# Global attention in row blocks of 32 partitions, two heads side by side

## The diff under test

Each head now has a block of 32 partitions of its own in `ks` and `qs`: 8 dimensions in 4 rows each (maximum, high, low and high again, the masks being made by the host and one VectorE operation). Products for the exponentials and for the maxima take 32 rows; the two heads of a pair ("duo") lie in neighbouring blocks, the next duo in the other half. The rings are split: `ps_s`, two slots of two banks, for scores and outputs, and `ps_e`, three banks, for exponentials and turned maxima. One VectorE reduction covers 512 keys of two heads; one exponential covers 512 columns of one head. The value weights have 9 columns instead of 32 with zeros. The outputs are turned by a product with a selection matrix that also adds up the four column blocks, and GpSimd's spreading of the queries goes. Scores run 11 units ahead, a unit being 2 heads by 512 keys by 128 queries for the maxima, and 2 heads by 256 keys by 256 queries for the exponentials.

```diff
-HPG = 4
+HROWS = 32
+HPG = P // HROWS
 HGROUPS = GH // HPG
-HROWS = HPG * GD
-RING = 3
-GROUP = 4
-GROUPS = TILES // GROUP
-PSLOTS = 4
+COPIES = HROWS // GD
+DUOS = GH // 2
+CHUNK = TILES * P // BANK
+UNITS = OWNT * CHUNK
+LEAD = UNITS + 3
 TURN = 1
-LEAD = 7
-VCOL = 32
+SRING = 2
+ERING = 3
+PSLOTS = 6
+VCOL = GD + 1
+MLOW = HROWS // 2
...
+            qs = between.enter_context(nc.sbuf_tensor("qs", [P, HGROUPS, OWN], F32R))
+            low_rows = between.enter_context(nc.sbuf_tensor("low_rows", [P, 1], F32))
+            out_sel = between.enter_context(nc.sbuf_tensor("out_sel", [P, 2 * VCOL], F32))
+            ident_r = between.enter_context(nc.sbuf_tensor("ident_r", [P, P], F32R))
...
-KEY_PARTS = ((0, 0), (2, 0), (1, 1))
+KEY_PARTS = ((1, 0), (3, 0), (2, 1))
 
 
 def move_keys(sp, g, part, ks, ksplit, k_in):
 
     r, half = part
-    sp.dma_start(ks[r * HROWS:(r + 1) * HROWS, g, :].bitcast(F32),
-                 ksplit[half][g * HROWS:(g + 1) * HROWS].bitcast(F32)).then_inc(k_in[g], 16)
...
+    rows = slice(g * HPG * GD, (g + 1) * HPG * GD)
+    sp.dma_start(ks[r:P:COPIES, g, :].bitcast(F32), ksplit[half][rows].bitcast(F32)).then_inc(k_in[g], 16)
...
+            pool.memset(vs[:, :, :, GD:VCOL], 1.0).then_inc(g_const, 1)
+            pool.memset(ks[:].bitcast(F32), 1.0).then_inc(g_const, 1)
...
+    def rows_of(d, jj):
+
+        first = (d % 2) * half + jj * HROWS
+        return slice(first, first + HROWS)
+
+    def both_rows(d):
+
+        return slice((d % 2) * half, (d % 2 + 1) * half)
...
+        prob = sb("prob", [P, PSLOTS, 2 * OWN])
+        part = sb("part", [P, 2, OWNT, 2, CHUNK])
+        nmax = sb("nmax", [P, 2, OWNT, 2])
+        mcols = sb("mcols", [P, 2, OWNT, 2, HROWS], F32R)
...
+        ps_s = pb("ps_s", [P, SRING, 2, BANK])
+        ps_e = pb("ps_e", [P, ERING, BANK])
+        ps_o = pb("ps_o", [P, 2, OWN])
...
             def reduce_scores(u):
...
+                d, t, c = u // UNITS, u % UNITS // CHUNK, u % CHUNK
+                dve.wait_ge(p_max, u + 1)
+                dve.tensor_reduce(part[:, d % 2, t, :, c:c + 1], ps_s[:, SSLOT["scores", u] % SRING], AX.X,
+                                  ALU.max).then_inc(v_max, 1)
...
+                    dve.tensor_reduce(nmax[:, d % 2], part[:, d % 2], AX.X, ALU.max, negate=True).then_inc(v_nmax, 1)
+                    dve.wait_ge(v_nmax, d + 1)
+                    need(dve, p_maxt, d - 1)
+                    dve.tensor_copy(mcols[:, d % 2, :, :, 0], nmax[:, d % 2]).then_inc(v_mhi, 1)
+                    dve.wait_ge(v_mhi, d + 1)
+                    dve.tensor_tensor(mcols[:, d % 2, :, :, MLOW], nmax[:, d % 2], mcols[:, d % 2, :, :, 0].bitcast(F32),
                                       ALU.subtract).then_inc(v_mcols, 1)
...
+            def finish_heads(d):
+                dve.wait_ge(p_ot, d + 1)
+                need(dve, v_otok, d - 1)
+                o = ps_s[:, SSLOT["output", d] % SRING, 0, 0:OWNT * 2 * VCOL].rearrange("p (t j m) -> p t j m", t=OWNT, j=2)
+                dve.reciprocal(rden[:, d % 2], o[:, :, :, GD]).then_inc(v_rden, 1)
+                dve.wait_ge(v_rden, d + 1)
+                dve.tensor_tensor(otok[:, :, 2 * d * GD:2 * (d + 1) * GD].rearrange("p t (j m) -> p t j m", j=2),
+                                  o[:, :, :, 0:GD], rden[:, d % 2].unsqueeze(3).broadcast_to([P, OWNT, 2, GD]),
+                                  ALU.mult).then_inc(v_otok, 1)
+
+            dve.memset(ps_o[:], 0.0).then_inc(v_zeros, 1)
+            dve.memset(mcols[:].bitcast(F32), 0.0).then_inc(v_zeros, 1)
+            dve.wait_ge(v_zeros, 2)
...
+            def save_max(d):
+                act.wait_ge(p_maxt, d + 1)
+                act.activation(qs[both_rows(d), d // 2, :], ps_e[both_rows(d), ESLOT["maxima", d] % ERING, 0:OWN],
+                               ACT.Copy).then_inc(a_max, 1)
+
+            def exponentials(i):
+                act.wait_ge(p_exp, i + 1)
+                need(act, p_pv, i // 2 - PSLOTS // 2 + 1)
+                act.activation(prob[:, i % PSLOTS], ps_e[:, ESLOT["exp", i] % ERING], ACT.Exp,
+                               scale=GD ** -0.5).then_inc(a_exp, 1)
+
+            def save_o(d):
+                act.wait_ge(p_pv, UNITS * (d + 1))
+                need(act, p_ot, d - 1)
+                act.activation(oacc[:, d % 2], ps_o[:, d % 2], ACT.Copy).then_inc(a_oacc, 1)
 
             for w in range(-LEAD, TOTAL):
...
+                for jj in range(2):
+                    if w >= 0:
+                        exponentials(2 * w + jj)
+                if u % UNITS == TURN and UNITS <= u <= DUOS * UNITS + TURN:
+                    save_max(u // UNITS - 1)
+                if w % UNITS == 0 and w >= UNITS:
+                    save_o(w // UNITS - 1)
+                if w % UNITS == 2 and 0 <= w // UNITS < SHARES:
+
+                    cols = slice(w // UNITS * INNER, (w // UNITS + 1) * INNER)
+                    act.wait_ge(weights["w_in"][w // UNITS], 16)
...
+            def free_score_slot(user):
+                n = SSLOT[user]
+                if n >= SRING:
+                    what, at = SUSERS[n - SRING]
+                    pe.wait_ge(v_max if what == "scores" else v_otok, at + 1)
+                return n % SRING
+
+            def free_exp_slot(user):
+                n = ESLOT[user]
+                if n >= ERING:
+                    what, at = EUSERS[n - ERING]
+                    pe.wait_ge(a_exp if what == "exp" else a_max, at + 1)
+                return n % ERING
...
             def max_scores(u):
...
+                d, t, c = u // UNITS, u % UNITS // CHUNK, u % CHUNK
+                if u % (2 * UNITS) == 0:
+                    pe.wait_ge(k_in[d // 2], 16 * len(KEY_PARTS))
+                r = free_score_slot(("scores", u))
+                for jj in range(2):
+                    rows = rows_of(d, jj)
+                    last = pe.matmul(ps_s[:, r, jj, :], qs[rows, d // 2, t * P:(t + 1) * P],
+                                     ks[rows, d // 2, c * BANK:(c + 1) * BANK], start=True, stop=True)
+                last.then_inc(p_max, 1)
+
+            def turn_max(d):
+                pe.wait_ge(v_mcols, d + 1)
+                r = free_exp_slot(("maxima", d))
+                rows = both_rows(d)
+                pe.matmul(ps_e[:, r, 0:OWN], ident_r[rows, :], qs[rows, d // 2, :], start=True, stop=False,
+                          skip_group_check=True)
                 for t in range(OWNT):
-                    last = pe.matmul(ps_ring[3 * HROWS:, r, t * P:(t + 1) * P], mcols[:, h % 2, t, :].bitcast(F32), ident[:],
-                                     start=True, stop=True)
+                    last = pe.matmul(ps_e[rows, r, t * P:(t + 1) * P],
+                                     mcols[:, d % 2, t].rearrange("p j m -> p (j m)").bitcast(F32), ident[:], start=False,
+                                     stop=True, skip_group_check=True)
                 last.then_inc(p_maxt, 1)
...
+            def exp_scores(w, k):
+                d, tile = w // UNITS, w % UNITS * 2 + k
+                if w % UNITS == 0 and k == 0:
+                    pe.wait_ge(a_max, d + 1)
+                for jj in range(2):
+                    user = ("exp", 2 * w + jj)
+                    r = free_exp_slot(user) if k == 0 else ESLOT[user] % ERING
+                    rows = rows_of(d, jj)
+                    mm = pe.matmul(ps_e[:, r, k * OWN:(k + 1) * OWN], ks[rows, d // 2, tile * P:(tile + 1) * P],
+                                   qs[rows, d // 2, :], start=True, stop=True)
+                    if k == 1:
+                        mm.then_inc(p_exp, 1)
 
...
             def value_products(w):
...
+                d = w // UNITS
+                if w == 0:
+                    pe.wait_ge(v_zeros, 1)
+                if w % UNITS == 0:
+                    need(pe, a_oacc, d)
+                pe.wait_ge(a_exp, 2 * w + 2)
+                for jj in range(2):
+                    for k in range(2):
+                        group = (2 * jj + k) * HROWS
+                        last = pe.matmul(ps_o[group:group + VCOL, d % 2, :], vs[:, 2 * d + jj, w % UNITS * 2 + k, :],
+                                         prob[:, (2 * w + jj) % PSLOTS, k * OWN:(k + 1) * OWN], start=(w % UNITS == 0),
+                                         stop=(w % UNITS == UNITS - 1), skip_group_check=True)
                 last.then_inc(p_pv, 1)
...
+            def turn_o(d):
+                pe.wait_ge(a_oacc, d + 1)
+                r = free_score_slot(("output", d))
                 for t in range(OWNT):
-                    last = pe.transpose(ps_ring[:, r, t * P:(t + 1) * P], oacc[:, h % 2, t * P:(t + 1) * P], ident[:])
+                    last = pe.matmul(ps_s[:, r, 0, t * 2 * VCOL:(t + 1) * 2 * VCOL], oacc[:, d % 2, t * P:(t + 1) * P],
+                                     out_sel[:], start=True, stop=True)
                 last.then_inc(p_ot, 1)
 
             for w in range(-LEAD, TOTAL + 3):
```

(201 more changed lines are left out.)

68 lines of the change are left out of this document (15 added, 53 removed).

## What the kernel has to compute

```python
def _L0_attn_ref(x, Wv, Wk, Wq, Wo, bo):          # x: (1, 2048, 128), 16 heads of 8
    values = (x @ Wv).reshape(n, s, h, d)
    keys = (x @ Wk).reshape(n, s, h, d)
    queries = (x @ Wq).reshape(n, s, h, d)
    energy = jnp.einsum('nqhd,nkhd->nqkh', queries, keys)
    attention = jax.nn.softmax(energy / np.sqrt(d).astype(np.float32), axis=2)
    out = jnp.einsum('nqkh,nkhd->nqhd', attention, values)
    return out.reshape(n, s, e) @ Wo + bo

xn = _layernorm(x, axis=-1)
s = _L0_attn_ref(xn, ...)                         # the change is in here
g = _silu(_L0_ffn_ref(xn, ...))                   # 6 layers of windowed attention and a gated feed-forward
return x + s * g
```

## Baseline

| | |
|---|---|
| measured time, median of 3 | 598.77 us (598.5 to 602.96) |
| profiled execution, span of the slowest core (6) | 609.9 us; spans of the eight cores 589.4 to 609.9 |
| mean granted clock, cores 0, 1, 6, 7 | 0.920 to 0.923 |
| mean granted clock, cores 2, 3, 4, 5 | 0.959 to 0.965 |
| busy on core 6: TensorE, VectorE, ScalarE, GpSimd | 534.8 (88%), 479.4 (79%), 416.1 (68%), 286.9 (47%) us |
| exponentials: ScalarE, 64 of 1,024 columns | 65.4 us busy, 44.5 us idle before them, 44.3 of it for TensorE |
| row maxima: VectorE, 128 of 512 columns | 81.9 us busy, 31.9 us idle before them |

### Its profile

The page is one execution under the profiler, slowest core; times in us unless marked ns, Lnnn a source line. Parts: engine busy times, 40 slices in busy tenths (PEclk is TensorE's granted clock), DMA queues, the critical chain, the costliest instruction groups (busy, mean ns, idle before and its releaser), DMA issues. The chain is left out here.

```text
span 609.9 us, 14218 instructions; the slowest of 8 cores (589.4 to 609.9 us)
## 1 busy us (share of the span) xinstructions
PE 534.8 (88%) x5088; PEld 392.4 (64%) x5088; DVE 479.4 (79%) x1085; ACT 416.1 (68%) x795; POOL 286.9 (47%) x232
## 2 busy tenths in 40 slices
PE   0569599999999559999999997899999999999984
PEld 0245256556665337877788775677887777887773
DVE  5747276667662879999999878999999999898852
ACT  1752365555556157888889878687898888898773
POOL 9345130000000686647776438767665777544610
PEclk9986688888888679999999999999999999999997
DMA  4059730000000032232432530353222622141220
GB/s 116 0 123 174 246 112 1 1 2 1 2 1 0 1 94 67 64 92 71 105 77 77 146 89 2 105 147 102 72 71 71 178 71 70 44 123 49 72 71 9
DMA packets 24148, 44.47 MB, mean 73 GB/s; under 512 B 4752, under 2 KB 9248, under 8 KB 23696
## 3 DMA queue, kind: packets, MB, share of 16 engines
q1 hardware_dynamic: 22672, 41.89, 25.6%
q0 software_dynamic: 688, 1.41, 1.7%
q10 hardware_dynamic: 720, 0.26, 0.2%
HBM read 19.30 MB, written 0.13 MB: 32 GB/s over the span
## 5 line engine op out<-in xcount | busy, mean ns | idle before, releaser
L793 POOL TENSOR_TENSOR rotn<-rot,rnorm 128x512 f32<-128x512 f32 x82 | 84.8, 1044 | 82.1 <-ACT rnorm L1019 70.3
L467 DVE TENSOR_REDUCE part<-ps_ring 128x1 f32<-128x512 f32 x128 | 81.9, 685 | 31.9 <-PE ps_ring L548 31.2
L518 ACT ACTIVATE prob<-ps_exp 128x1024 f32<-128x1024 f32 x64 | 65.4, 1024 | 44.5 <-PE ps_exp L567 44.3
L776 POOL TENSOR_TENSOR tab<-rope_sb,scales 128x256 f32<-128x256 f32 x21 | 19.5, 927 | 118.0 <-POOLq L388 111.7
L789 POOL TENSOR_TENSOR rot<-rot 128x512 f32<-128x512 f32 x42 | 53.5, 1275 | 43.0 <-DVE rot L859 43.0
L548 PE MATMUL ps_ring<-ks,qs 128*128 128x512 f32 x128 | 55.4, 524 | 3.3 <-DMA ks<-w_lo 2.7
L991 ACT ACTIVATE kT<-turns 64x512 f32<-64x512 f32 x84 | 49.5, 589 | 9.7 <-PE turns L1098 8.6
L577 PE MATMUL ps_o<-prob,vs 128*32 128x256 f32 x512 | 47.7, 450 | 7.7 <-ACT prob L518 7.7
L1098 PE MATMUL turns<-ident,rotn 128*128 128x128 f32 x328 | 47.6, 278 | 6.1 <-POOL rotn L793 3.6
L1109 PE MATMUL qvp<-w_hi,x_hi 128*128 128x512 f32 x82 | 40.4, 493 | 13.3 <-issue 7.0
L784 POOL TENSOR_TENSOR rot<-rot 128x512 f32<-128x512 f32 x40 | 50.1, 1274 | 0.0
(11 more groups left out here) (159 smaller groups left out, 1310.2 us busy)
## 6 DMA issues: line engine op xcount, KB each, us to landing
vwin<-vtile SPq DMA_DIRECT2D x120, 128.0 KB, 2.4
w_raw<-in_lqkv SPq DMA_DIRECT2D x18, 512.0 KB, 4.5
vwin<-vtile SPq DMA_DIRECT2D x80, 64.0 KB, 2.0
wo_sb<-in_lwo SPq DMA_DIRECT2D x6, 512.0 KB, 7.3
w_sb<-in_lw SPq DMA_DIRECT2D x6, 384.0 KB, 8.0
ks<-w_hi SPq DMA_DIRECT2D x8, 256.0 KB, 4.6
w_sb<-in_lw SPq DMA_DIRECT2D x6, 192.0 KB, 8.0
xin<-in_x_all SPq DMA_DIRECT2D x4, 256.0 KB, 7.5
```

Source lines behind the costliest of these rows:

```text
L467: dve.tensor_reduce(part[:, h % 2, t, c + k:c + k + 1], ps_ring[:, n % RING, :], AX.X, ALU.max).then_inc(v_ring, 1)
L518: act.activation(prob[:, w % PSLOTS], ps_exp[:, w % 2], ACT.Exp, scale=GD ** -0.5).then_inc(a_exp, 1)
L793: pool.tensor_tensor(rotn[:, part, HEADS[h]], rot[:, part, HEADS[h]], rnorm[:, part, HEADS[h]].unsqueeze(2).broadcast_to([P, PAIRS, HD]), ...
```

## Expected

TensorE was taken to bound the global attention. Units falling from 1.95 to 1.45 us save 31 us over 62 units, fewer turns a few more, 36 in all, giving 563 us, range 548 to 588.

## On the chip

Run time went down by 5.2%.

| | before | after |
|---|---|---|
| median, us | 598.96 (598.5 to 602.96) | 571.93 (568.34 to 616.11) |
| ratio | | 0.9481, 95% interval 0.9429 to 0.9533 |
| spans of the eight cores in the profiled execution | 589.4 to 609.9 | 561.7 to 566.6 |
| granted clock from 80 to 140 us | 0.81 on cores 0, 1, 6, 7; 1.00 on cores 2 to 5 | 1.00 on all |

The ratio leaves out the executions after the change in which the cores of one die had a lower clock (571.93, 610.5 and 616.11 us; 568.34 and 569.59 remain), and the profiled execution of before, whose slowest core spans 609.9 us, is longer than any that was timed. The kernel became 5.2% faster, 31 us (598.96 x 0.0519).

A forecast was written before the change was run, and what follows sets the result against it.

The forecast's parts named there:

- 36 us forecast for the attention: Global attention: 31 us saved over 62 units plus a few more from half as many turns of maxima and outputs.
- what follows stayed, as predicted: Stages after the global attention: claimed to stay as they were, with no gain or loss.
- A unit of 1.45 us, saving 31 us over 62 units: Global attention, 1,024 exponential columns: 1.95 us of TensorE becomes 1.45, saving 0.5 us on each of 62 units.
- The two engine times under it: Per unit: VectorE's one-pass reduction of 1,024 columns somewhat under 1.29 us; ScalarE's two exponentials of 512 about 1.19.
- the 1.95 us of before: TensorE's time per unit on core 6 before: 0.64 us and 0.64 for score products, 0.66 for value products.
- some 5 us for fewer turns: Global attention: half as many turns of maxima and outputs save a few us beyond the 31, making 36.
- Three engines that wait on one another: Attention unit: TensorE about 1.3 us, VectorE 1.35, ScalarE 1.3; with three exponential banks they wait, giving 1.45.
- The longer lead hides behind the weight transfers: Start of the attention: scores running further ahead cost nothing, since ScalarE waits for weight transfers anyway.
- The other side: Attention: row blocks run serially or TensorE gets half its clock; unit about 2.1 us, kernel 608; slower given 0.08.

## Review

### Why the prediction was right

**The main cause.** The kernel became 31 us faster chiefly because the score products of four heads run side by side in blocks of 32 partitions. The time of the six score products of a unit (1,024 columns of exponentials) shows it. At full clock they take 0.43 us instead of 1.12, and two heads 11.7 us instead of 15.4 on a core at full clock before. With all products put into one block, nothing else about their number or size changed, the six took 2.00 us against 0.73 in four blocks, both at 1.2 GHz; the padded products of the kernel before took 2.00 us at that clock too. With two blocks at work it lay between, 1.15 us. The times of the two kernels made for this, 666.98 us with one block and 637.27 with the two heads of a pair in one, show less: both stayed at 1.2 GHz to the end of the stage.

The Trainium skill, "TensorE: Matmul & The Clock Gate", Part 3, "Packing small matmuls — row/col tiling", says that products in different row groups overlap, and gives a speedup of 3.07 for four of them with 512 columns. The traces agree in kind: a factor of 2.7 (2.00 / 0.73) for two products of 512 and four of 256 columns.

**The balance of the sum: 36 us forecast for the attention, 21 to 26 measured.** From the first score product to the last copy of outputs the stage took 137.0 to 138.1 us on the four cores at full clock before, and 111.7 to 117.1 on the eight cores after. On core 5, the slowest after the change, it went from 137.9 to 117.1 us, 21 less; it began 6.7 us earlier (43.62 to 36.96); and what follows stayed, as predicted (412.9 and 412.5 us). That makes the 28 us between the spans of this core, 594.4 and 566.6. The other 3 of the 31 us lie between the profiled and the timed executions; no trace shows where. So the total came close to the forecast partly by luck: the start, which the forecast had at nothing, made up for part of what the attention did not give.

**A unit of 1.45 us, saving 31 us over 62 units: right in the new size, partly by luck in the old.** Measured are 11.7 / 8 = 1.46 us. The two engine times under it held as well: 1.22 us for a reduction in one pass, forecast at under 1.29, and 2 x 0.597 = 1.19 for the exponentials, as forecast. But the 1.95 us of before left out the turns of maxima and outputs and came from a core granted 0.81; with the turns it was 17.7 / 8 = 2.21 us there, and 15.4 / 8 = 1.93 on the cores at full clock. The forecast then added some 5 us for fewer turns, although the measured 1.46 already holds them. At full clock throughout, eight pairs of heads save 8 x (15.4 - 11.7) = 30 us.

**Three engines that wait on one another: half right.** TensorE and ScalarE do, through the ring of exponential banks: between 75 and 160 us the trace of the changed kernel has ScalarE waiting 12.5 us for exponential products, and TensorE's weight loads 8.1 + 5.6 us for exponentials. VectorE was named as the third and is not: in that stretch nothing waits for its maxima, and with its maxima in two passes again the kernel took 568.21 us, as the changed one.

**The longer lead hides behind the weight transfers: true, but the wait behind which it hides was not harmless.** ScalarE still waited for weights, 1.7 to 6.3 us on the eight cores, so the lead cost nothing. But TensorE, idle in the meantime, was at half clock up to 70 to 77 us, where a unit takes 1.70 us (72.45 to 74.15) instead of about 1.25. With the split of the weights moved five units later both were gone, and the kernel took 559.8 us. The stage then took 107.5 to 108.3 us on all cores, 30 less than at full clock before: what the steady state promises, and still not 36.

**What the prediction did not see: the start.** The change also takes the clearing of value weights and query rows from GpSimd. While GpSimd wrote, VectorE's small operations in the layer norm of the first tokens stood still, 4.83 us for one that takes 0.17 otherwise; after the change the stage began 4.5 to 6.7 us earlier on every core. With as many columns written again it began 7.7 us later and the kernel took 574.08 us, 5 to 6 more; that is the most that this part can be of the 31 us.

**The other side, half the clock or blocks one after the other, 608 us:** neither decided. Half the clock came for the first part of the stage, as it had before the change (core 3, 45 to 53 and 66 to 70 us). Blocks one after the other came only where all products were put into one block, and there with half the clock to the end: 666.98 us, far more than that estimate.

### What to carry to other kernels

Where a product contracts over few rows, give each operand a block of partitions of its own and issue products of different blocks next to each other: four heads on a quarter of the array each beat one head on the full array padded with zeros, but products that share one block took as long here as the padded ones at the same clock (2.00 us for six), and TensorE did not leave half its clock. When one engine's share of a tuned stage falls, look for the wait that was covered until then, here a transfer of weights early in the stage, and move the work that needs it away from where it idles TensorE. And look at what a rewrite takes off GpSimd: its long writes can hold VectorE.

### What the runs showed of the hardware

- TensorE counted as busy for 170 of 170 us and was granted 0.50 (1.2 GHz) throughout, in the kernel with all score products in one block; with the two heads of a pair in one block likewise, 60 of 60 us. The same instructions spread over four blocks had the full clock from 70 to 77 us on, depending on the core. So a TensorE that counts as busy without a gap can stay at the lower level. What decides it was not separated here.
- In the profiled execution of before four cores, 0 and 1 on one die and 6 and 7 on the other, were granted 0.81 for the whole middle of the stage, between the two levels, and the other four 1.00, with the same program; their spans were 608.8 to 609.9 us against 589.4 to 594.4. In the profiled execution after the change all eight had 1.00 from 80 to 140 us; one execution of each does not show that the change brought this. Why these four was not looked into.
- GpSimd's writes do not hold every VectorE operation. In the trace of before, while GpSimd wrote from 15.28 to 18.79 us, a reciprocal of 128x4 at 15.89 took its usual 0.17 us and a reduction at 16.67 its 0.69, but the scaling of 128x4 elements at 17.39 took 1.43, up to the end of the write (18.82 and 18.79 us):

```profile
15.89 0.17 DVE L248 RECIPROCAL rstd<-std 128x4 f32<-128x4 f32 x1
16.67 0.69 DVE L242 TENSOR_REDUCE var<-sq 128x4 f32<-128x512 f32 x1 [0.61 <-ACT sq L279]
17.39 1.43 DVE L244 TENSOR_SCALAR var<-var 128x4 f32<-128x4 f32 x1
```

The Trainium skill, "SBUF — State Buffer", section "SBUF: two separate sides", says that one pair of ports is an exclusive lock, for the whole instruction, between GpSimd and such VectorE operations as use a second port. The trace agrees as far as the held operation ends with the write and others pass; which operations use that port no run here shows.
